# A mixture-of-experts turn on one core: the expert tile is normalised by ScalarE instead of VectorE

## The chip, the cores and the metric

The kernel runs on one core of a Trainium2 chip. The metric is the time of one execution on the device, in microseconds (us). TensorE does matrix products into PSUM, VectorE and ScalarE work element by element on SBUF and PSUM, GpSimd (POOL) on SBUF, and SyncE (SP) issues most of the DMAs. Each engine works through a queue of its own in order and waits on semaphores.

## What is computed

The input x is 8 sequences of 1024 tokens of 256 numbers. The result is x plus two branches on the normalised x: a Mamba block (projection, causal convolution, selective scan, gate, projection, layer norm) and a mixture of eight experts, of which each token uses two. The change lies in the expert branch:

```python
h = jnp.einsum('td,edh->teh', xf, w1) + b1
h = _ln(h, ln1_g, ln1_b)
h = jax.nn.gelu(h, approximate=False)
y = jnp.einsum('teh,ehd->ted', h, w2) + b2
out = jnp.einsum('ted,te->td', y, combine)
out = _ln(out + xf, ln_g, ln_b)
```

Here `_ln` subtracts the mean over the 512 hidden numbers of a token and divides by the root of the variance plus 1e-5, then multiplies by a gain and adds a bias.

## The kernel before

First, tokens are normalised, routed and sorted by expert into blocks of 128 tokens. Then come 136 turns, one for each block. 128 of them are merged with the scan: 16 chunks of 512 time steps, 8 turns to a chunk, each turn with two of the 16 states. A hardware loop goes over 8 batches; its body is written out for the two chunks (`half`) and eight turns (`pr`). The last 8 turns have no scan. At the end the two branches are summed and normalised.

The order of the work is written by hand, for each engine, in the body of that loop, and semaphores join the queues. In turn u the engines do this:

- TensorE (`block.tensor`): transposes the normalised tile (`transpose_h`, L854), forms the next block's hidden layer in `psH` (`up`, L864 and L866), does one projection of the next chunk if the turn has one (`task`, L919, list `TASKS`), spreads C rows (`spread_C`, L883), transposes a block's input (L846), forms the output of the block before (`down`, L874 and L876) and sums states (`add_up`, L892). In the first turn of a chunk there are also the Mamba output projection (`project_out`, L950) and a seed (L903).
- VectorE (`block.vector`): four scans (`scan_of`, L1155), statistics and their aggregate of `psH` (`hidden_stats`, L1176 and L1179), two products with C (`times_C`, L1171), the normalise (`hidden_norm`, L1184), and in some turns the convolution (L1207, L1210), the residue of B and C (L1219, L1225), the step sizes (`finish_dt`, L1230 and L1233), the gate (L1239) or the copy of the Mamba output (L1197).
- ScalarE (`block.scalar`): takes a projection out of PSUM (`take`, L634 to L650), makes four decays for the next turn (`decay_of`, L585), the root of the variance as exp(-0.5 ln(var + eps)) (`hidden_root`, L610 and L612), copies the next block's transposed input (`copy_xT`, L595), loads gelu's table (`with_gelu`, L626), copies an output (`copy_y`, L601), does four gelus (`gelu`, L618) and loads the table of exp and ln (`with_exp`, L623). In some turns the middle part of B and C (L656, L657), softplus (L676, L680), or a silu with its own table load (L661, L671) stands among these.
- GpSimd: two products for the scan's inflow (L484), each turn.

The tile passes from `psH` through `h_norm` (SBUF) and `psT` (PSUM) to `h_T`. There is one buffer of each of the first three, so `up` of the next block waits until the normalise has read `psH` (`norm_done`).

Of the kernel before, what the change touches and what calls it, by code (L numbers as in the profile page):

```python
# [16 lines left out]
ALU = mybir.AluOpType  # L17
ACT = mybir.ActivationFunctionType
# [7 lines left out]
P = 128  # L26
# [54 lines left out]
def build_program(nc, x, W_in, b_in, conv_w, conv_b, W_bc, b_bc, W_dt, b_dt, A_log, D_skip, W_out, b_out,  # L81
# [12 lines left out]
    with ctx:  # L94
        def sb(name, shape, dt=F32):
            return ctx.enter_context(nc.sbuf_tensor(name, shape, dt))

        def pb(name, shape):
            return ctx.enter_context(nc.psum_tensor(name, shape, F32))

        def sem(name):
            return ctx.enter_context(nc.semaphore(name))
# [26 lines left out]
        eps_col = sb("eps_col", [P, 1])  # L129
# [13 lines left out]
        class Carve:  # L143
# [75 lines left out]
        h_norm = sb("h_norm", [P, HIDDEN])  # L219
# [4 lines left out]
        hstats = sb("hstats", [P, 6])  # L224
        hmv = sb("hmv", [P, 2])
        hln = sb("hln", [P, 1])
        held = sb("held", [P, 1])
        hrs = sb("hrs", [P, 1])
        tiles_of, tiles_end, skipped = (sb(f"te{i}", [P, EXPERTS]) for i in range(3))
# [4 lines left out]
        psH = pb("psH", [P, HIDDEN])  # L234
# [7 lines left out]
            xT_loaded ssm_ready gate_ready xpad_free xpad_ready gate_raw gate_done conv_ready xc_ready bc_ready  # L242
            bc_taken bc_rest_ready bc_mid_ready dt_ready bcp_ready soft_taken soft_exp soft_ready dtx_ready seed_done B_stored B_loaded0 B_loaded1 repC_ready
            exp_done dbx_done scan_done hC_done sum_done y_taken yT_ready y_gated out_ready mo_copied mo_stored
            xin_loaded xin_T xT_copied h_ready bn_done var_ready hln_ready rstd_ready norm_done hT_done gelu_done
            y_ready y_copied y_stored pool_consts
            e_bias e_xb e_mamba exn_ready e_chain e_var e_sqrt e_scale e_norm""".split()
        names += [f"{n}{q}" for n in ("ex_in", "ey_in", "e_done", "e_store") for q in range(END_BUFS)]
        S = {n: sem(n) for n in names}
# [277 lines left out]
        def _(act):  # L527
# [79 lines left out]
            def hidden_root(u):  # L607

                act.wait_ge(S["var_ready"], u + 1)
                nc.scalar.activation(hln[:, :], hmv[:, 1:2], ACT.Ln, bias=eps_col[:, 0:1]).then_inc(S["hln_ready"], 1)  # L610
                act.wait_ge(S["hln_ready"], u + 1)
                nc.scalar.activation(hrs[:, :], hln[:, :], ACT.Exp, scale=-0.5).then_inc(S["rstd_ready"], 1)  # L612

            def gelu(u, buf, e):

                act.wait_ge(S["hT_done"], u + 1 + 1)
                for k in range(KH):
                    a = nc.scalar.activation(h_T[:, buf, k, :], psT[:, k * P:(k + 1) * P], ACT.Gelu,  # L618
                                             scale=g1_T[:, bass.ds(e * KH + k, 1)], bias=be1_T[:, bass.ds(e * KH + k, 1)])
                a.then_inc(S["gelu_done"], 1)  # L620
# [80 lines left out]
            with act.Fori(0, BATCH) as b:  # L701
                for half in range(2):
                    for pr in range(PAIRS):
                        c = b * 2 + half
                        u = c * PAIRS + pr
# [28 lines left out]
            with act.Fori(0, (FFN_TURNS - MAMBA_TURNS) // 2) as j:  # L734
                for k in range(2):
                    u = MAMBA_TURNS + j * 2 + k
# [285 lines left out]
        def _(dve):  # L1022
            V = nc.vector
# [121 lines left out]
            def scan_of(u, n, k, half):  # L1145
                s = 2 * u + k
                buf = 2 * (n // 2 % 2) + k
                if k == 0:
                    dve.wait_ge(S["sum_done"], u + 1)
                dve.wait_ge(S["exp_done"], s + 1)  # L1150
                dve.wait_ge(S["dbx_done"], s + 2 + 1)
                for hd in range(KD):

                    start = 0.0 if half == 0 else h_last[:, hd, n:n + 1]
                    a = V.tensor_tensor_scan(h_sb[:, buf, hd], decay[:, k, hd], inflow[:, k, hd], start, ALU.mult, ALU.add)  # L1155
                a.then_inc(S["scan_done"], 1)

            def keep_last(u, n):

                buf = 2 * (n // 2 % 2)  # L1160
                dve.wait_ge(S["scan_done"], 2 * u + 2 + 2)
                chain.mark(V.tensor_copy(h_last[:, :, n:n + 2].rearrange("p h n -> p n h"), h_sb[:, buf:buf + 2, :, CHUNK - 1]))
# [11 lines left out]
            def hidden_stats(u):  # L1174
                dve.wait_ge(S["h_ready"], u + 1)
                V.bn_stats(hstats[:, :], psH[:, :]).then_inc(S["bn_done"], 1)  # L1176
                dve.wait_ge(S["bn_done"], u + 1)
                hold()
                V.bn_aggr(hmv[:, :], hstats[:, :]).then_inc(S["var_ready"], 1)  # L1179

            def hidden_norm(u):
                dve.wait_ge(S["rstd_ready"], u + 1)
                dve.wait_ge(S["hT_done"], u + 1)
                V.tensor_scalar(h_norm[:, :], psH[:, :], hmv[:, 0:1], hrs[:, 0:1], ALU.subtract, ALU.mult  # L1184
                                ).then_inc(S["norm_done"], 1)

            def pad_left(zero):

                if zero:
                    V.memset(xpad[:, :, 0:TAPS - 1], 0.0).then_inc(S["xpad_free"], 1)  # L1190
                else:
                    V.tensor_copy(xpad[:, :, 0:TAPS - 1], xpad[:, :, CHUNK:]).then_inc(S["xpad_free"], 1)
# [23 lines left out]
            def bc_residue(g, par):  # L1216

                dve.wait_ge(S["bc_taken"], g + 1)
                V.tensor_tensor(bc_rest, bc_f, bc_parts[par], ALU.subtract).then_inc(S["bc_rest_ready"], 1)  # L1219
# [86 lines left out]
            with dve.Fori(0, BATCH) as b:  # L1306
                with chain.turn(b, BATCH, 2 * PER_CHUNK + PAIRS):
                    for half in range(2):
                        for pr in range(PAIRS):
                            c = b * 2 + half  # L1310
                            u = c * PAIRS + pr
                            g, ahead = c + 1, 1 - half
                            scan_of(u, pr * 2, 0, half)
                            scan_of(u, pr * 2 + 1, 1, half)
                            if half == 0:
                                keep_last(u, pr * 2)
                            hidden_stats(u)
                            if pr == 1:
                                copy_mo(c)
                            if pr == TASKS.index("bc") + 1:  # L1320
                                bc_residue(g, ahead)
                            times_C(u, pr * 2, 0, half)
                            times_C(u, pr * 2 + 1, 1, half)
                            hidden_norm(u)
                            if pr == 0:
                                gate(c, ahead)
                                pad_left(ahead == 0)
                            if pr in (CONV_TURN - 1, CONV_TURN):
                                convolve(g, pr - CONV_TURN + 1)
                            if pr == TASKS.index("bc") + 1:  # L1330
                                bc_lowest(g, ahead)
                            if pr == DT_TAKEN:
                                finish_dt(g, ahead)
            gate(CHUNKS, 1)
            copy_mo(CHUNKS)
            with dve.Fori(MAMBA_TURNS, FFN_TURNS) as u:
                hidden_stats(u)
                hidden_norm(u)


            dve.wait_ge(S["w_end"], 16 * len(end_loads))
# [84 lines left out]
```

## Time and profile before

| | |
|---|---|
| median of 3 runs | 2176.09 us (2174.19 to 2176.15) |
| profiled execution | 2179.8 us, of which 2178.0 is the span shown in the views |
| TensorE busy | 1475.9 us, 68% of the span |
| VectorE busy | 1752.5 us, 80% |
| ScalarE busy | 1454.1 us, 67% |
| GpSimd busy | 969.0 us, 44% |
| the normalise (L1184) | 136 instructions, 109.7 us, 806 ns each |

The shares are means over stages that are limited by different things: the sorting at the start, the merged turns from about 280 to 1810 us, the eight turns without a scan, and the sum at the end. Which wait ends last in a stage is read from the timeline of that stage.

### The profile page before, as it was taken

Reading aid. Unit: us, or ns where it says so; the run is one execution under the profiler, and the core shown is the slowest. Engines: PE = TensorE matmul, PEld = TensorE weight load, DVE = VectorE, ACT = ScalarE, POOL = GpSimd, SP = SyncE. Lnnn points to the kernel's source line nnn. Section 1 sums busy time; section 2 is a strip of 40 time slices with the busy share of each in tenths; the row PEclk is TensorE's granted clock in tenths of the full one; section 3 lists DMA queues with packets and bytes.
Section 4 is the critical chain, followed back from the end, with each engine's and each line's share of the span. In section 5 each row is a group of like instructions: output and inputs, shape, how many; then the busy total and the mean of one; then the engine's idle time right before and its main releaser. Section 6 shows DMA issues by size and latency. Waiting matters only on the chain.

```text
span 2178.0 us, 30140 instructions
## 1 busy us (share of the span) xinstructions
PE 1475.9 (68%) x6618; PEld 941.7 (43%) x6619; DVE 1752.5 (80%) x2799; ACT 1454.1 (67%) x2532; POOL 969.0 (44%) x608
## 2 busy tenths in 40 slices
PE   4344488888888888888888888888888987300000
PEld 4333155555555555555555555555555554100000
DVE  6444588979898888889888888988888892299999
ACT  3222268878796887879688787968878796433333
POOL 3555644343443434344333433433443340377775
PEclk9999789999999999999999999999999999755555
DMA  6832522222222222222222222222222221344443
GB/s 210 268 120 109 195 72 81 81 72 81 77 87 70 83 72 78 77 78 93 70 81 71 82 73 81 93 70 81 71 82 71 83 92 38 96 130 148 154 153 119
DMA packets 143756, 214.65 MB, mean 99 GB/s; under 512 B 26438, under 2 KB 111814, under 8 KB 143577
## 3 DMA queue, kind: packets, MB, share of 16 engines
q1 hardware_dynamic: 126444, 170.43, 24.1%
q0 software_dynamic: 12288, 33.57, 4.6%
q10 hardware_dynamic: 4848, 8.56, 1.1%
q8 instruction: 79, 1.29, 0.3%
q14 instruction: 97, 0.79, 0.1%
HBM read 147.94 MB, written 64.56 MB: 98 GB/s over the span
## 4 chain that ended last, share of the span: by engine, by line
DVE 35%; PE 24%; issue 20%; ACT 14%; POOL 2%; another core or an unknown queue 2%; DVEq 1%; ACTq 1%; DMA 0%; SPq 0%; POOLq 0%
DVE area L1155 12%; PE psH L864 8%; ACT area L585 7%; PE psB L919 4%; DVE h_norm L1184 4%; PE psT L854 3%; PE psY L950 3%; DVE area L1380 3%; DVE more L1210 3%; DVE area L1171 2%; DVE area L1378 2%; DVE area L1353 2%; DVE hstats L1176 2%; DVE more L1358 2%
## 5 line engine op out<-in xcount | busy, mean ns | idle before, releaser
L484 POOL TENSOR_TENSOR area<-area,more 128x1024 f32<-128x1024 f32 x258 | 607.9, 2378 | 923.4 <-DVE area L1155 921.9
L585 ACT ACTIVATE area<-area,A_sb 128x512 f32<-128x512 f32 x516 | 331.3, 713 | 28.1 <-DVE area L1155 17.6
L1155 DVE TENSOR_TENSOR_SCAN area<-area,h_last 128x512 f32<-128x512 f32 x256 | 325.7, 1333 | 0.3
L864 PE MATMUL psH<-w_sb,ffn_xT 128*128 x548 | 323.2, 722 | 0.6 <-ACT ffn_xT L595 0.6
L1155 DVE TENSOR_TENSOR_SCAN area<-area 128x512 f32<-128x512 f32 x256 | 299.3, 1231 | 20.6 <-POOL area L484 20.3
L1171 DVE TENSOR_TENSOR area<-area,psC 128x1024 f32<-128x1024 f32 x256 | 299.8, 1212 | 6.1 <-PE psC L883 5.7
L874 PE MATMUL psX<-w_sb,h_T 128*128 x1096 | 259.2, 379 | 0.6 <-ACT y_out L601 0.6
L854 PE MATMUL psT<-ident,h_norm 128*128 128x128 f32 x544 | 100.8, 314 | 233.2 <-DVE h_norm L1184 200.9
L618 ACT ACTIVATE h_T<-psT,be_T,g_T 128x128 f32<-128x128 f32 x544 | 204.2, 458 | 77.3 <-PE psT L854 76.1
L892 PE MATMUL psY<-ident,area 128*128 128x128 f32 x2048 | 252.3, 276 | 0.0
L892 PEld LDWEIGHTS psY<-ident,area 128*128 128x128 f32 x2048 | 222.2, 142 | 18.9 <-issue 5.4
L874 PEld LDWEIGHTS psX<-w_sb,h_T 128*128 128x128 f32 x1096 | 197.3, 190 | 22.0 <-issue 0.8
L467 POOL DMA_INDIRECT sorted_x<-area,place x128 | 125.8, 983 | 125.0 <-DVE place L1130 88.3
L1184 DVE TENSOR_SCALAR h_norm<-psH,hmv,hrs 128x512 f32<-128x512 f32 x136 | 109.7, 806 | 85.4 <-ACT hrs L612 85.2
L623 ACT ACT_TABLE_LOAD x137 | 175.8, 1283 | 2.4
L854 PEld LDWEIGHTS psT<-ident,h_norm 128*128 128x128 f32 x544 | 64.7, 153 | 260.6 <-DVE h_norm L1184 204.5
L626 ACT ACT_TABLE_LOAD x136 | 174.5, 1283 | 2.4
L864 PEld LDWEIGHTS psH<-w_sb,ffn_xT 128*128 128x128 f32 x548 | 116.2, 235 | 91.0 <-issue 91.0
L513 POOL DMA_INDIRECT area<-sorted_y,place_y x128 | 123.8, 967 | 55.4 <-issue 29.1
L919 PE MATMUL psB<-area,W_in_sb 128*128 128x512 f32 x272 | 135.0, 619 | 4.7 <-issue 3.2
L1176 DVE BATCH_NORM_STATS2 hstats<-psH 128x6 f32<-128x512 f32 x136 | 92.8, 683 | 38.0 <-PE psH L866 38.0
L760 ACT ACTIVATE more<-more,eps_col 128x4 f32<-128x4 f32 x32 | 9.5, 297 | 162.9 <-issue 139.3
(173 smaller groups left out, 2321.8 us busy)
## 6 DMA issues: line engine op xcount, KB each, us to landing
more<-B_rows_d SPq DMA_DIRECT2D x130, 512.0 KB, 3.9
xin<-sorted_x SPq DMA_DIRECT2D x138, 128.0 KB, 2.0
sorted_y<-y_out SPq DMA_DIRECT2D x138, 128.0 KB, 1.7
area<-xnT_d SPq DMA_DIRECT2D x18, 512.0 KB
mamba_d<-mo_stage SPq DMA_DIRECT2D x17, 512.0 KB, 3.4
area<-L_attn_x SPq DMA_DIRECT2D x8, 1024.0 KB
xnT_d<-w_sb ACTq DMA_DIRECT2D x16, 512.0 KB
w_sb<-L_ffn_w SPq DMA_DIRECT2D x16, 512.0 KB
```

What stands on the lines that cost most here:

```text
L484: pool.tensor_tensor(inflow[:, k], dtx, B_rep[par][:, k].rearrange("p (a t) -> p a t", a=1).to_broadcast([P, KD, CHUNK]), ALU.mult).then_i ...
L585: e = nc.scalar.activation(decay[:, k, hd], dt_sb[par][:, hd], ACT.Exp, scale=A_sb[:, hd, n:n + 1])
L618: a = nc.scalar.activation(h_T[:, buf, k, :], psT[:, k * P:(k + 1) * P], ACT.Gelu, scale=g1_T[:, bass.ds(e * KH + k, 1)], bias=be1_T[:, ba ...
L623: nc.scalar.preload_act_table_set("natural_log_exp_and_others")
L854: m = nc.tensor.transpose(psT[:, k * P:(k + 1) * P], h_norm[:, k * P:(k + 1) * P], ident[:, :])
L864: nc.tensor.matmul(psH[:, :], ffn_xT[:, k, :], w1_sb[:, bass.ds(e, 1), k, :].rearrange("p o h -> p (o h)"), start=(k == 0), stop=False)
L874: nc.tensor.matmul(psX[:, DIM:2 * DIM], h_T[:, buf, k, :], w2_sb[:, bass.ds(e, 1), k, :].rearrange("p o d -> p (o d)"), start=(k == 0), st ...
L892: m = nc.tensor.matmul(psY[:, q * DIM + hd * P:q * DIM + (hd + 1) * P], h_sb[:, 2 * buf + k, hd, q * P:(q + 1) * P], ident[:, :], is_trans ...
L919: m = nc.tensor.matmul(dst, weights[k], src[:, k], start=(k == 0), stop=(k == KD - 1))
L1155: a = V.tensor_tensor_scan(h_sb[:, buf, hd], decay[:, k, hd], inflow[:, k, hd], start, ALU.mult, ALU.add)
L1171: V.tensor_tensor(h, h, psC[:, k * CHUNK:(k + 1) * CHUNK].rearrange("p (a t) -> p a t", a=1) .to_broadcast([P, KD, CHUNK]), ALU.mult).then ...
L1184: V.tensor_scalar(h_norm[:, :], psH[:, :], hmv[:, 0:1], hrs[:, 0:1], ALU.subtract, ALU.mult).then_inc(S["norm_done"], 1)
```

## The change

ScalarE's `hidden_root` goes on after the root. It copies the mean with its sign changed, multiplies that by the root to have a shift, and makes the normalised tile out of PSUM in one instruction as scale times input plus shift. It waits on semaphores between its own dependent instructions and, ahead of the last, for the transposes of the tile before. VectorE's `hidden_norm` is gone, from the merged turns and from the last eight; it keeps the statistics and their aggregate.

```diff
             def hidden_root(u):
 
                 act.wait_ge(S["var_ready"], u + 1)
-                nc.scalar.activation(hln[:, :], hmv[:, 1:2], ACT.Ln, bias=eps_col[:, 0:1]).then_inc(S["hln_ready"], 1)
+                nc.scalar.activation(hln[:, :], hmv[:, 1:2], ACT.Ln, bias=eps_col[:, 0:1])
+                nc.scalar.activation(hnm[:, :], hmv[:, 0:1], ACT.Copy, scale=-1.0).then_inc(S["hln_ready"], 1)
                 act.wait_ge(S["hln_ready"], u + 1)
                 nc.scalar.activation(hrs[:, :], hln[:, :], ACT.Exp, scale=-0.5).then_inc(S["rstd_ready"], 1)
+                act.wait_ge(S["rstd_ready"], u + 1)
+                nc.scalar.activation(hsh[:, :], hnm[:, :], ACT.Copy, scale=hrs[:, 0:1]).then_inc(S["shift_ready"], 1)
+                act.wait_ge(S["shift_ready"], u + 1)
+                act.wait_ge(S["hT_done"], u + 1)
+                nc.scalar.activation(h_norm[:, :], psH[:, :], ACT.Identity, scale=hrs[:, 0:1], bias=hsh[:, 0:1]
+                                     ).then_inc(S["norm_done"], 1)
...
-            def hidden_norm(u):
-                dve.wait_ge(S["rstd_ready"], u + 1)
-                dve.wait_ge(S["hT_done"], u + 1)
-                V.tensor_scalar(h_norm[:, :], psH[:, :], hmv[:, 0:1], hrs[:, 0:1], ALU.subtract, ALU.mult
-                                ).then_inc(S["norm_done"], 1)
...
                             times_C(u, pr * 2, 0, half)
                             times_C(u, pr * 2 + 1, 1, half)
-                            hidden_norm(u)
...
             with dve.Fori(MAMBA_TURNS, FFN_TURNS) as u:
                 hidden_stats(u)
-                hidden_norm(u)
```

On ScalarE, in the merged turn that takes a time-step projection (L649, L650 before; L658, L659 in the changed file), the queue before reads, from the decays to gelu's table load:

```order
L585 ACTIVATE area<-area,A_sb 128x512 x2
L610 ACTIVATE hln<-hmv,eps_col 128x1
L612 ACTIVATE hrs<-hln 128x1
L589 REGISTER_ALU
L595 ACTIVATE ffn_xT<-psX 128x256
L626 ACT_TABLE_LOAD
```

and in the changed kernel, where all line numbers have moved:

```order
L587 ACTIVATE area<-area,A_sb 128x512 x2
L612 ACTIVATE hln<-hmv,eps_col 128x1
L613 ACTIVATE hnm<-hmv 128x1
L615 ACTIVATE hrs<-hln 128x1
L617 ACTIVATE hsh<-hnm,hrs 128x1
L620 ACTIVATE h_norm<-psH,hsh,hrs 128x512
L591 REGISTER_ALU
L597 ACTIVATE ffn_xT<-psX 128x256
L635 ACT_TABLE_LOAD
```

Three instructions now stand between the decays and the copy of the next block's input (`ffn_xT`), and the tile is written here.

On VectorE, in the next turn of the same chunk, which ends in the step sizes (L1230 before, L1233 after), the queue before reads, from the last two scans on:

```order
L1155 SCALAR_TENSOR_TENSOR area<-area 128x512 x2
L1162 COPY h_last<-area 128x2x2
L1176 BN_STATS hstats<-psH 128x6
L1029 MEMSET held 128x1
L1179 BN_AGGR hmv<-hstats 128x2
L69 REGISTER_ALU
L1171 TENSOR_TENSOR area<-area,psC 128x1024 x2
L1184 TENSOR_SCALAR h_norm<-psH,hmv,hrs 128x512
L1230 TENSOR_TENSOR area<-area,more 128x1024
```

and after:

```order
L1164 SCALAR_TENSOR_TENSOR area<-area 128x512 x2
L1171 COPY h_last<-area 128x2x2
L1185 BN_STATS hstats<-psH 128x6
L1038 MEMSET held 128x1
L1188 BN_AGGR hmv<-hstats 128x2
L69 REGISTER_ALU
L1180 TENSOR_TENSOR area<-area,psC 128x1024 x2
L1233 TENSOR_TENSOR area<-area,more 128x1024
```

Here the step sizes follow the products with C with nothing between them.

## Rows read from the trace of the kernel before

**Rows 1.** Windows: stretch, length, busy us of five engines, TensorE's clock, DMA.

```profile
380.00:1800.00 1420.00, 1212.95 (x5538) 760.66 (x5537) 1237.93 (x1472) 1139.31 (x1955) 560.24 (x239) 0.95 0.24 79
```

**Rows 2.** Waits of VectorE: who for whom, us in total, times, longest.

```profile
DVE h_norm L1184 <- ACT hrs L612: 85.2, 62, 2.3
```

**Rows 3.** Timeline, TensorE: start, length, line, tile, idle time before and its releaser.

```profile
1050.87 1.11 PE L854 MATMUL psT<-ident,h_norm 128*128 128x128 f32 x4 [4.64 <-issue]
...
1066.39 0.60 PE L854 MATMUL psT<-ident,h_norm 128*128 128x128 f32 x4
...
1135.51 0.92 PE L854 MATMUL psT<-ident,h_norm 128*128 128x128 f32 x4 [3.62 <-DVE h_norm L1184]
...
1139.51 0.39 PE L866 MATMUL psH<-b_rows,ones_bf 3*128 x1
...
1146.70 0.65 PE L854 MATMUL psT<-ident,h_norm 128*128 128x128 f32 x4 [0.75 <-DVE h_norm L1184]
...
1149.01 0.39 PE L866 MATMUL psH<-b_rows,ones_bf 3*128 x1
...
1160.78 0.60 PE L854 MATMUL psT<-ident,h_norm 128*128 128x128 f32 x4
...
1214.37 0.66 PE L854 MATMUL psT<-ident,h_norm 128*128 128x128 f32 x4 [0.57 <-DVE h_norm L1184]
...
1227.03 0.66 PE L854 MATMUL psT<-ident,h_norm 128*128 128x128 f32 x4 [3.56 <-DVE h_norm L1184]
```

**Rows 4.** Timeline, ScalarE, odd chunk, from the third to the last turn.

```profile
1174.64 1.28 ACT L661 ACT_TABLE_LOAD   x1 [1.32 <-DVE more L1210]
...
1181.35 0.28 ACT L610 ACTIVATE hln<-hmv,eps_col 128x1 f32<-128x1 f32 x1
...
1193.59 0.38 ACT L595 ACTIVATE ffn_xT<-psX 128x256 f32<-128x256 f32 x1
...
1195.15 1.28 ACT L626 ACT_TABLE_LOAD   x1
...
1203.76 0.38 ACT L595 ACTIVATE ffn_xT<-psX 128x256 f32<-128x256 f32 x1
...
1207.25 1.28 ACT L623 ACT_TABLE_LOAD   x1
1209.34 0.69 ACT L649 ACTIVATE more<-psB,b_dt_sb 128x512 f32<-128x512 f32 x1 [0.81 <-PE psB L919]
1209.93 0.68 ACT L650 ACTIVATE area<-psB,b_dt_sb 128x512 f32<-128x512 f32 x1
...
1212.95 0.28 ACT L610 ACTIVATE hln<-hmv,eps_col 128x1 f32<-128x1 f32 x1
1213.27 0.20 ACT L612 ACTIVATE hrs<-hln 128x1 f32<-128x1 f32 x1
1213.43 0.38 ACT L595 ACTIVATE ffn_xT<-psX 128x256 f32<-128x256 f32 x1
...
1224.47 0.28 ACT L610 ACTIVATE hln<-hmv,eps_col 128x1 f32<-128x1 f32 x1
```

**Rows 5.** Timeline, VectorE, the normalise of turn 14 of that batch.

```profile
1213.51 0.81 DVE L1184 TENSOR_SCALAR h_norm<-psH,hmv,hrs 128x512 f32<-128x512 f32 x1 [0.30 <-ACT hrs L612]
```

**Rows 6.** Timeline, ScalarE, turns 6 to 10 of that batch.

```profile
1121.86 0.38 ACT L595 ACTIVATE ffn_xT<-psX 128x256 f32<-128x256 f32 x1
...
1132.65 0.28 ACT L610 ACTIVATE hln<-hmv,eps_col 128x1 f32<-128x1 f32 x1
...
1145.21 0.28 ACT L610 ACTIVATE hln<-hmv,eps_col 128x1 f32<-128x1 f32 x1
...
1158.26 0.28 ACT L610 ACTIVATE hln<-hmv,eps_col 128x1 f32<-128x1 f32 x1
...
1168.44 0.28 ACT L610 ACTIVATE hln<-hmv,eps_col 128x1 f32<-128x1 f32 x1
```

**Rows 7.** Timeline, ScalarE, one of the eight turns without a scan.

```profile
1838.49 0.38 ACT L595 ACTIVATE ffn_xT<-psX 128x256 f32<-128x256 f32 x1 [1.48 <-PE psX L876]
```

## What I predict

> **What bounds the kernel now.** I began with the busy times per stretch. From 380 to 1800 us, which is nearly all of the 128 merged turns, VectorE is busy 1237.93 of 1420 us (87%), ScalarE 1139.31 (80%) and TensorE 1212.95 (85%) at a mean granted clock of 0.95 [rows 1]. No engine is full, so the question is who waits for whom. In the view of waits, VectorE stands idle ahead of the normalise for 85.2 us, in 62 of 136 turns, until ScalarE's root is there [rows 2]: in these turns it is not VectorE that sets when the normalise runs. Then I followed the timeline of one batch (two chunks, 16 turns, numbered 0 to 15), as the trace shows it from 1050.87 us on. Four moments are used below: T is where TensorE starts the four transposes of the normalised tile (L854), H where ScalarE starts the logarithm (L610), N where the normalise ends, and C the time from H to N. The reader is to see three kinds of turn in [rows 3].
>
> - TensorE alone sets T1 and T9: their transposes have no idle time before them, because the output projection, the next input projection and the seed are queued ahead. T8 to T9 is 160.78 - 146.70 = 14.08 us (times less 1000). T0 to T1 is 15.52, the same work with a slower start.
> - T0 follows an idle stretch of 4.64 us that is put down to issue, at the loop's end, and not to the normalise.
> - In all other turns T waits for the normalise.
>
> In turn 14 the chain is: H 1212.95, logarithm 0.28, root from 1213.27 for 0.20 [rows 4], VectorE's normalise 1213.51 for 0.81 [rows 5], transposes at 1214.37 [rows 3]. So C is now 1214.32 - 1212.95 = 1.37, and T is N + 0.05.
>
> **The change part by part.** It takes the 0.81 us normalise out of VectorE's queue, 136 times, and puts three instructions and four waits into ScalarE's, between the root and the copy of the next tile (L595).
>
> *New C.* No row shows the three new instructions; the nearest price them. Logarithm 0.28. The negated mean is a 128x1 instruction without a pointer operand, like the root: 0.20, of which 0.05 overlaps (L612 and L595 overlap by 0.04, L649 and L650 by 0.10), so 0.15. Root 0.20. The shift has a pointer operand, like the logarithm: 0.28. The normalise reads 512 elements of PSUM like L649, which has one pointer and takes 0.69; a second pointer is worth logarithm less root, 0.08, so 0.77. Between dependent instructions lie 0.04 (1213.23 to 1213.27), three times [rows 4]. The sum is 0.28 + 0.15 + 0.20 + 0.28 + 0.77 + 0.12 = 1.80. Lower bound: the copy costs 0.10, pointers nothing (0.20 and 0.69): 1.59. Upper bound: the copy 0.20, the normalise 0.85 with the second pointer twice as dear, the handovers 0.08 each: 0.28 + 0.20 + 0.20 + 0.28 + 0.85 + 0.24 = 2.05. I take 1.80, since two of its five parts stand in the rows as they are.
>
> The Trainium skill (ScalarE: Activation LUTs, section "What ACT_TABLE_LOAD costs") gives 186 ns plus 0.833 ns per element, 93 ns more for each pointer operand, and an overlap of 93 ns back to back. The logarithm's 0.28 and root's 0.20 agree with it nearly. Worked out from it, an estimate, C is 0.28 + 0.09 + 0.19 + 0.28 + 0.80 + 0.12 = 1.76, which makes the sum below +9 instead of +14. The same page's "Rules for kernel authors" says to put add and multiply on VectorE; here 0.81 stands against 0.77, so engine speed decides nothing, only whose queue pays.
>
> *The turns after.* ScalarE's queue runs in order, so in turns that it sets, N to N is the sum of its work with no gaps. From the rows of turns in which it did not wait [rows 4]:
> - copy of the next tile to the end of the second table load: 1203.76 to 1207.25 plus 1.28 = 4.77; it starts 0.04 before N ends, so N + 4.73;
> - a time-step projection's two reads and four decays up to H: 1209.34 to 1212.95 = 3.61; a second read by itself adds 1209.93 - 1209.34 = 0.59;
> - gelu's end through the convolution's silu, with its extra table load, up to the next H: 1174.64 to 1181.35 = 6.71;
> - the middle B/C parts: 1193.59 to 1195.15 against 0.40 ordinarily, 1.16 extra.
>
> For those turns after:
> - T1 to N2: T9 to H10 is 1168.44 - 1160.78 = 7.66 [rows 3, 6], since the projection that ScalarE waits for is unmoved: + 1.80 = 9.46.
> - N2 to N3, with the silu behind the gelu, which ends 1207.25 - 1203.76 = 3.49 after the copy's start: -0.04 + 3.49 + 6.71 + 1.80 = 11.96.
> - N3 to N4, the gate's silu (same shape and load) and the B/C reads: 0.59 more, 12.55.
> - N4 to N5: 4.73 + 1.16 + 0.01 + 3.61 + 1.80 = 11.31.
> - N5 to N6: 4.73 + 0.01 + 3.61 + 1.80 = 10.15.
> - N6 to N7, softplus, VectorE's two additions behind it, scans, decays: copy to H is 1132.65 - 1121.86 = 10.79 [rows 6], so 12.55. In the odd chunk 1224.47 - 1213.43 = 11.04 [rows 4], so 12.80.
>
> T1 to T7: 9.46 + 11.96 + 12.55 + 11.31 + 10.15 + 12.55 + 0.05 = 68.03; before 1135.51 - 1066.39 = 69.12 [rows 3]: -1.09. This chunk gains because VectorE's lateness after the projection and the B/C residue held the normalise back.
> T7 to T8: H8 is 9.70 after T7 [rows 6], + 1.80 + 0.05 = 11.55; before 11.19: +0.36.
> T8 to T9: H9 is 11.56 after T8, + 1.85 = 13.41, still under 14.08: free. T15 to the next T0, and T0 to T1, are free in the same way: by the row of H8 the normalise comes 9.70 + 1.80 = 11.5 after T15, ahead of the stretch at the loop's end, and T0 to T1 is 15.52 of TensorE's own.
> T9 to T15: the same list with 12.80: 68.28; before 1227.03 - 1160.78 = 66.25: +2.03.
>
> A batch comes to -1.09 + 0.36 + 2.03 = +1.30, eight batches to +10.4. In the last 8 turns, without a scan, H stands behind a copy that waited 1.48 us for TensorE [rows 7], so all is one chain and each pays 1.80 - 1.37 = 0.43: +3.4. Sum +13.8, on the profiled execution's 2179.8 us (span 2178.0): 2193.6. The median of the runs lies 3.7 lower, so I forecast 2176.1 + 13.8 = 2190.
>
> *What I cost at nothing.* VectorE's 0.81 and its 85.2 us of waiting: once gone, its scans start earlier, but the next decays are queued on ScalarE behind gelu and a table load, so the scans wait or lie idle there. If this cover were absent, 128 x 0.81 = 104 us would come off. The transposes still find the previous gelu done, and gelu at N + 2 finds the transposes done at N + 0.7, so ScalarE's wait for them goes. Behind the new waits on ScalarE stand the copy L595 and the table load; the up-projection needs the copy at N + 0.7 and has it at N + 0.34. At N + 4.73 the time-step projection has just arrived: it came at 1209.34, which is N13 + 4.69 (in turn 14 the copy starts 0.48 after H, so 0.89 before N; N13 is 1203.76 + 0.89 = 1204.65), so the old wait of 0.81 vanishes. No DMA is added or moved in its queue; SP's tile loads and stores wait for the same transposes and copies as before.
>
> **The rivals.**
> - *A cheaper chain makes it faster.* C counts in 13 of 16 turns of a batch and in the 8 last: 13 x 8 + 8 = 112 times. The gain breaks even at C = 1.80 - 13.8/112 = 1.68 and is 9.7 us at the lower bound 1.59: 2166. It would need pointer operands to be free, against the logarithm's 0.28. Chance 0.09.
> - *VectorE was the bound.* If the 87% [rows 1] meant that VectorE's queue sets every merged turn, each would lose 0.81 us: 2176 - 104 = 2072. Against it stand the 62 waits for ScalarE's root [rows 2] and T1 and T9, which TensorE sets: 0.03. The Trainium skill (Perfetto Trace Analysis, "Optimizing Scalar/DVE Operations") says that offloading to ScalarE may make sense if VectorE is saturated; by the waits it is not.
> - *TensorE's clock on the path, for better.* T7's transposes follow 3.62 us of idleness, and up to the end of L866 the stretch takes 1139.90 - 1135.51 = 4.39; T8's, after 0.75, takes 1149.40 - 1146.70 = 2.70 [rows 3], work at the 1.2 GHz level in the one and at 2.4 in the other. The slow ones at T7 and T15 hold up the copy of the sums. New positions could spare some: 1.69 x 16 = 27 us at most, 2163. Partly so, it would eat the loss: no change, 0.17; wholly so, 0.06.
> - *The clock, for worse.* N4 to N5 is 11.31 where TensorE has about 9.1 of work (N13 to N14 is 9.67, of which it idled 0.57 [rows 3]), so it idles some 2.2 us ahead of T5 and T13, and no row has such a turn. If the clock falls there, the time-step projection is 1.69 later and ScalarE waits 1.65 in two turns of 16: +26, 2216. Chance 0.11.
>
> **How the numbers follow.** The forecast, 2181 to 2206, has 0.54; within it the new C moves the time by 1.1 us per 0.01. My measure of no change is 0.2%, 4.4 us, about what a measurement of this kernel can tell. Faster, 0.18: the three gains. Same, 0.17: the clock giving most of it back. Slower, 0.65: the forecast and the clock for worse. The range is 2169 to 2215: it cuts off VectorE as the bound, most of the two cheaper cases and what lies above one extra fall of the clock.
>
> **What would show it.** Right: C at 1.7 to 1.9; VectorE's busy time 110 us less; ScalarE's 150 to 175 more, its waits for TensorE's transposes near nothing; T7 some 1.1 us earlier after T1, T15 some 2.0 us later after T9; T1 and T9 with no idle time before them. Wrong: if VectorE's scans turn out late in ordinary turns, if the normalise takes under 0.65 or over 0.9 us, or if the even chunk loses too.

## The result and the profile after

The changed kernel takes 2201.55 us (median of 6 runs, 2198.77 to 2205.68) against 2174.83 us for the kernel before (6 runs beside it, 2169.51 to 2176.15). The ratio is 1.0131, with a 95% interval of 1.0114 to 1.0148: slower, by about twice what was forecast. One further execution of the changed kernel took 7966.58 us; it is outside the median, and its cause is not known. The profiled execution took 2203.46 us with a span of 2201.6 us, so 23.7 us more than the profiled one before; it is this pair that the trace can explain.

The first two parts of the page after, busy time by engine and the start of the chain that ended last, show whose queue now sets the pace:

```profile
PE 1484.8 (67%) x6618; PEld 940.2 (43%) x6619; DVE 1706.8 (78%) x2663; ACT 1595.0 (72%) x2940; POOL 966.9 (44%) x608
...
ACT 31%; PE 29%; issue 17%; DVE 15%; POOL 3%; another core or an unknown queue 2%; ACTq 1%; DVEq 1%; DMA 0%; SPq 0%; POOLq 0%
```

The same parts of the page before:

```profile
PE 1475.9 (68%) x6618; PEld 941.7 (43%) x6619; DVE 1752.5 (80%) x2799; ACT 1454.1 (67%) x2532; POOL 969.0 (44%) x608
...
DVE 35%; PE 24%; issue 20%; ACT 14%; POOL 2%; another core or an unknown queue 2%; DVEq 1%; ACTq 1%; DMA 0%; SPq 0%; POOLq 0%
```

On the chain, VectorE falls from 35 to 15% and ScalarE rises from 14 to 31%. ScalarE is 140.9 us busier, VectorE 45.7 less. The windows of after (as in [rows 1], then two stretches of 4 us that are used further down) and its waits:

```profile
380.00:1800.00 1420.00, 1206.32 (x5471) 749.59 (x5470) 1189.76 (x1337) 1245.25 (x2283) 550.66 (x236) 0.94 0.24 77
1315.40:1319.40 4.00, 3.96 (x10) 1.49 (x11) 4.00 (x4) 3.95 (x8) 0.24 (x1) 0.67 0.15 49
1123.90:1127.90 4.00, 3.97 (x12) 1.84 (x13) 4.00 (x4) 3.95 (x8) 0.11 (x1) 1.00 0.16 52
```

```profile
PE psT L863 <- ACT h_norm L620: 217.9, 113, 4.0
...
DVE area L1233 <- ACT more L689: 76.3, 16, 5.1
DVE hstats L1185 <- PE psH L875: 71.5, 14, 7.4
...
ACT h_T L627 <- PE psT L863: 15.4, 7, 3.0
```

Three waits of the kernel before that answer to the last three:

```profile
ACT h_T L618 <- PE psT L854: 76.1, 75, 3.9
...
DVE hstats L1176 <- PE psH L866: 38.0, 14, 4.6
...
DVE area L1230 <- ACT more L680: 25.1, 16, 1.6
```

VectorE's wait of [rows 2] is gone, and VectorE waits elsewhere: 76.3 us for the softplus (25.1 before) and 71.5 us for the up-projection (38.0 before). ScalarE's wait for the transposes is down to 15.4 us in 7 turns (76.1 us in 75 before).

The new instructions, as groups (busy us, mean ns of one, idle before), and then ScalarE's timeline around the normalise of turn 14, which answers to [rows 4]:

```profile
L620 ACT ACTIVATE h_norm<-psH,hsh,hrs 128x512 f32<-128x512 f32 x136 | 105.8, 778 | 4.5
...
L617 ACT ACTIVATE hsh<-hnm,hrs 128x1 f32<-128x1 f32 x136 | 40.1, 295 | 4.4
...
L613 ACT ACTIVATE hnm<-hmv 128x1 f32<-128x1 f32 x136 | 25.8, 190 | 0.0
```

```profile
1223.10 0.69 ACT L658 ACTIVATE more<-psB,b_dt_sb 128x512 f32<-128x512 f32 x1 [1.63 <-PE psB L928]
...
1226.71 0.28 ACT L612 ACTIVATE hln<-hmv,eps_col 128x1 f32<-128x1 f32 x1
1226.89 0.19 ACT L613 ACTIVATE hnm<-hmv 128x1 f32<-128x1 f32 x1
1227.12 0.20 ACT L615 ACTIVATE hrs<-hln 128x1 f32<-128x1 f32 x1
1227.35 0.29 ACT L617 ACTIVATE hsh<-hnm,hrs 128x1 f32<-128x1 f32 x1
1227.68 0.78 ACT L620 ACTIVATE h_norm<-psH,hsh,hrs 128x512 f32<-128x512 f32 x1
1228.36 0.38 ACT L597 ACTIVATE ffn_xT<-psX 128x256 f32<-128x256 f32 x1
```

C, from the start of the logarithm to the end of the normalise, is 1228.46 - 1226.71 = 1.75 us; 1.80 was taken. The first row shows a wait that the forecast held to be gone: ScalarE stands 1.63 us for the time-step projection. To see why, here are TensorE's rows at T4 and T5 in two batches (T: the transposes, L863; behind them the matmuls of the up-projection, L873, which L875 ends):

```profile
1112.47 1.12 PE L863 MATMUL psT<-ident,h_norm 128*128 128x128 f32 x4 [3.34 <-ACT h_norm L620]
1113.38 2.86 PE L873 MATMUL psH<-w_sb,ffn_xT 128*128 x4
1116.17 0.39 PE L875 MATMUL psH<-b_rows,ones_bf 3*128 x1
...
1123.93 0.66 PE L863 MATMUL psT<-ident,h_norm 128*128 128x128 f32 x4 [0.96 <-ACT h_norm L620]
1124.42 1.88 PE L873 MATMUL psH<-w_sb,ffn_xT 128*128 x4
...
1133.98 0.66 PE L863 MATMUL psT<-ident,h_norm 128*128 128x128 f32 x4 [0.96 <-ACT h_norm L620]
...
1304.11 0.66 PE L863 MATMUL psT<-ident,h_norm 128*128 128x128 f32 x4 [1.73 <-ACT h_norm L620]
1304.60 1.88 PE L873 MATMUL psH<-w_sb,ffn_xT 128*128 x4
1306.41 0.39 PE L875 MATMUL psH<-b_rows,ones_bf 3*128 x1
...
1315.44 0.66 PE L863 MATMUL psT<-ident,h_norm 128*128 128x128 f32 x4 [2.24 <-ACT h_norm L620]
1315.93 2.82 PE L873 MATMUL psH<-w_sb,ffn_xT 128*128 x4
...
1327.10 0.66 PE L863 MATMUL psT<-ident,h_norm 128*128 128x128 f32 x4 [0.96 <-ACT h_norm L620]
```

In the first batch turn 4 is slow (transposes 1.12, up-projection 2.86) and turn 5 fast: T5 to T6 is 1133.98 - 1123.93 = 10.05. In the second, turn 4 is fast (0.66, 1.88), TensorE idles 2.24 before T5, and in turn 5 the same four matmuls take 2.82: T5 to T6 is 11.66, 1.61 more. The two windows above are these two turns 5: a granted clock of 1.00 in the one and 0.67 in the other, that is, all at the higher level (2.4 GHz) and partly at the lower (1.2 GHz). Such an idle stretch does not always bring a slow turn. In another batch TensorE idles as long ahead of T13, and turn 13 is fast:

```profile
830.63 0.66 PE L863 MATMUL psT<-ident,h_norm 128*128 128x128 f32 x4 [2.23 <-ACT h_norm L620]
831.12 1.88 PE L873 MATMUL psH<-w_sb,ffn_xT 128*128 x4
```

The intervals between the starts of the transposes, means over the 8 batches of either trace, in us:

| from turn | before | forecast | after |
|---|---|---|---|
| 0 | 15.75 | no change | 16.23 |
| 1 | 10.29 | 9.51 | 9.42 |
| 2 | 11.90 | 11.96 | 11.84 |
| 3 | 13.41 | 12.55 | 12.41 |
| 4 | 11.23 | 11.31 | 11.43 |
| 5 | 9.67 | 10.15 | 10.05 in 4 batches, 11.66 in 4 |
| 6 | 12.71 | 12.55 | 12.43 |
| 7 | 11.16 | 11.55 | 11.45 |
| 8 | 14.08 | 14.08 | 14.07 |
| 9 | 10.22 | 9.51 | 9.43 |
| 10 | 12.14 | 11.96 | 11.84 |
| 11 | 11.55 | 12.55 | 12.41 |
| 12 | 10.00 | 11.31 | 11.42 |
| 13 | 9.67 | 10.15 | 10.05 in 4 batches, 11.66 in 4 |
| 14 | 12.66 | 12.80 | 12.67 |
| 15 | 15.22 | no change | 14.98 |

(The forecasts from turns 1 and 9 are its 9.46, which ends at the normalise, plus the 0.05 to the transposes.) Added up over 8 batches, the merged turns lose 16.8 us. Of this 2 turns x 4 batches x 1.61 = 12.9 us are the slow turns 5 and 13. Of the 3.9 us that are left, 1.9 lie in the intervals from turns 0 and 15, which the forecast held free (+3.9 and -2.0), and 2.0 in those from turns 1 to 14, ScalarE's longer queue, where 10.4 were forecast with C at 1.80 (8 x 13 places x 0.05 = 5.2 less with 1.75). The last 8 turns lose 5.2 us (3.4 forecast), among them one slow turn. The merged turns begin 1.95 us later, which no step of the change explains. The sum is 24.0 against 23.6 of the spans.

### The profile page after: what moved, and what is told of

Same layout as the page of the kernel before. It is cut to its first block, busy times and chain, and to the rows that moved or that the text cites. A ratio compares the mean times of both kernels' runs of the same rounds, so it can differ in the third digit from the quotient of the medians.

```text
span 2201.6 us, 30412 instructions
## 1 busy us (share of the span) xinstructions
PE 1484.8 (67%) x6618; PEld 940.2 (43%) x6619; DVE 1706.8 (78%) x2663; ACT 1595.0 (72%) x2940; POOL 966.9 (44%) x608
## 4 chain that ended last, share of the span: by engine, by line
ACT 31%; PE 29%; issue 17%; DVE 15%; POOL 3%; another core or an unknown queue 2%; ACTq 1%; DVEq 1%; DMA 0%; POOLq 0%; SPq 0%
ACT area L587 12%; PE psH L873 9%; PE psB L928 5%; DVE area L1164 4%; PE psY L901 3%; PE psY L959 3%; PE psT L863 3%; DVE area L1381 2%; ACT h_norm L620 2%; ACT h_T L627 2%; PE psX L883 2%; DVE area L1379 2%; ACT hsh L617 2%; ACT L632 2%
## 5 line engine op out<-in xcount | busy, mean ns | idle before, releaser
L1164 DVE TENSOR_TENSOR_SCAN area<-area,h_last 128x512 f32<-128x512 f32 x256 | 345.0, 1408 | 13.3 <-PE psY L901 13.1
L1164 DVE TENSOR_TENSOR_SCAN area<-area 128x512 f32<-128x512 f32 x256 | 317.8, 1302 | 32.2 <-PE psY L901 13.3
L873 PE MATMUL psH<-w_sb,ffn_xT 128*128 x548 | 326.8, 729 | 0.6 <-ACT ffn_xT L597 0.6
L863 PE MATMUL psT<-ident,h_norm 128*128 128x128 f32 x544 | 98.6, 309 | 246.2 <-ACT h_norm L620 217.9
L627 ACT ACTIVATE h_T<-psT,be_T,g_T 128x128 f32<-128x128 f32 x544 | 204.3, 462 | 15.8 <-PE psT L863 15.4
L863 PEld LDWEIGHTS psT<-ident,h_norm 128*128 128x128 f32 x544 | 63.8, 152 | 273.6 <-ACT h_norm L620 218.1
L873 PEld LDWEIGHTS psH<-w_sb,ffn_xT 128*128 128x128 f32 x548 | 114.1, 230 | 89.8 <-issue 89.8
L1185 DVE BATCH_NORM_STATS2 hstats<-psH 128x6 f32<-128x512 f32 x136 | 92.8, 682 | 71.5 <-PE psH L875 71.5
L620 ACT ACTIVATE h_norm<-psH,hsh,hrs 128x512 f32<-128x512 f32 x136 | 105.8, 778 | 4.5
```

Of the source, the lines that this page charges most:

```text
L863: m = nc.tensor.transpose(psT[:, k * P:(k + 1) * P], h_norm[:, k * P:(k + 1) * P], ident[:, :])
L873: nc.tensor.matmul(psH[:, :], ffn_xT[:, k, :], w1_sb[:, bass.ds(e, 1), k, :].rearrange("p o h -> p (o h)"), start=(k == 0), stop=False)
```

## The experiments

The theory after the result: ScalarE's queue and C set the intervals, as the sum has it, and the greater part of the loss is the slow turns 5 and 13. The rivals: VectorE's relief or a new lateness elsewhere makes the time; or the copy and shift do. In all edits below, repeated input transposes write the same values again; they fill TensorE's idle time ahead of the next turn's transposes. Each ratio is to the kernel before, run beside the edited one; its median was 2175.88, 2181.49 or 2179.19 us on the three chips used, so ratios are the surer comparison between experiments.

**1. Fill the idle time ahead of turns 5 and 13.** After, with the input transposes of a later tile (u + 2) done six times in turns 4 and 12:

```
-                        transpose_x(u + 2)
+                        transpose_x(u + 2, 6 if pr == 4 else 1)
```

> The changed kernel, with TensorE's two input transposes of turns 4 and 12 of a batch done six times instead of once (same values, some 1.2 us more work there). It fills the 2.2 us that TensorE idles ahead of T5 and T13. Theory (ScalarE's queue plus a fall of TensorE's clock after that idleness): the up-projection behind T5 and T13 takes 2.7 us in all 8 batches, T5 to T6 and T13 to T14 are 10.05 everywhere instead of 11.66 in half of them, and the time falls by about 13 us, to some 2189. Rival (the 11.66 comes from ScalarE's own queue or from VectorE): the 11.66 stay and the time stays at 2201 or grows by a few us.

Measured: 2179.59 us, ratio to before 1.0021 (1.0006 to 1.0036), where the change alone stands at 1.0131. Its TensorE rows at T12 and T13, to be read beside those at T4 and T5 above:

```profile
1178.79 0.66 PE L863 MATMUL psT<-ident,h_norm 128*128 128x128 f32 x4 [1.73 <-ACT h_norm L620]
1179.29 1.88 PE L873 MATMUL psH<-w_sb,ffn_xT 128*128 x4
...
1190.12 0.66 PE L863 MATMUL psT<-ident,h_norm 128*128 128x128 f32 x4 [1.14 <-ACT h_norm L620]
1190.61 1.88 PE L873 MATMUL psH<-w_sb,ffn_xT 128*128 x4
...
1200.18 0.66 PE L863 MATMUL psT<-ident,h_norm 128*128 128x128 f32 x4 [0.96 <-ACT h_norm L620]
```

Turn 12 is fast with 1.73 idle before it, as turn 4 of the second batch above; but ahead of T13 only 1.14 is idle, and the up-projection takes 1.88. The interval from turn 13 is 1200.18 - 1190.12 = 10.06, and so it is from turns 5 and 13 of all 8 batches; none is at 11.66. More work on TensorE made the kernel faster, so the slow turns were on the path. The gain is more than their 12.9 us, and more than the 13 expected: turns 7 and 0 were slow in 3 of 8 batches each where they had been in all (from turn 7: 10.57 instead of 11.45; from turn 0: 14.77 instead of 16.23). These numbers are those of the profiled execution, which at 2170.07 us was the fastest of the seven (up to 2184.47); the median fell by 22 us (24 by the ratios), the profiled merged turns by 33. Ahead of T7 TensorE idled 3.32 us in every batch, so the idle time alone does not decide which turn is slow; what else does is open.

**2. The control: the same filling in the kernel before.**

> Control: the kernel before with the filling of turns 4 and 12 that brought the changed kernel down. TensorE idles only 0.57 and 0.93 us there and its clock does not fall at T5 or T13, so the theory gives nothing back and up to 0.65 + 0.3 us a batch of delay: 2175 to 2184. If the filling helps in itself (another effect of the repeated transposes), 2155 to 2165.

Measured: 2175.86 us, ratio 0.9975 (0.9961 to 0.9989). The interval from turn 5 stays at 9.62. The filling is worth 0.25% where turns 5 and 13 were not slow, against 1.1% (1.0131 to 1.0021) in the changed kernel. That it is not nothing comes from the loop's end: the interval from turn 15 falls from 15.22 to 13.78, 11.5 us in all, though turn 15 is slow in 7 of 8 batches as before; TensorE idles 2.9 to 3.4 us ahead of T0, put down to issue, instead of 4.4 to 4.8. The intervals from turns 4 and 12 grow by 0.42 and 0.46. Why more instructions shorten the idle time at the loop's end is not shown.

**3. The same for turns 7 and 15.** The kernel before, with the input transposes of turns 6 and 14 done eleven times; and after, with both fillings:

```
-                        transpose_x(u + 2)
+                        transpose_x(u + 2, 11 if pr == 6 else 1)
```

> The kernel before, with TensorE's two input transposes of turns 6 and 14 done eleven times instead of once (same values, some 2.5 us more work there), so that of the 3.6 us that TensorE idles ahead of T7 and T15 about 1.1 are left. Theory (the up-projection behind T7 and T15 runs at the lower clock after the idleness, and the copy of the sums waits for it): the up-projection takes 2.7 instead of 4.2 to 4.4, T7 to T8 falls from 11.18 to 9.5 and T15 to T0 by as much, up to 27 us in all: 2149 to 2160. Rival (these two turns are set by softplus, scans and decays, the clock is off the path): 2174 to 2180.

> The changed kernel with both fillings, turns 4 and 12 six times, turns 6 and 14 eleven times. If the clock's falls are what the changed kernel pays beyond ScalarE's sum, T5 to T6 and T13 to T14 are 10.05 and T7 to T8 is 9.9 everywhere, and the time is about 13 + 27 below the changed kernel: 2160 to 2170, against 2180 with the first filling alone. If the fall of the run with the first filling was more than that by luck of position, no more than 2175 to 2180.

Measured: before filled 2155.56 us, ratio 0.9882 (0.9865 to 0.9898); after filled 2157.08 us, 0.9889 (0.9872 to 0.9906). T7 of the filled kernel before, which answers to T7 in [rows 3]:

```profile
1118.37 0.66 PE L854 MATMUL psT<-ident,h_norm 128*128 128x128 f32 x4 [1.44 <-DVE h_norm L1184]
1118.86 1.88 PE L864 MATMUL psH<-w_sb,ffn_xT 128*128 x4
1120.68 0.38 PE L866 MATMUL psH<-b_rows,ones_bf 3*128 x1
```

The stretch from T7 to the end of L866 is now 1121.06 - 1118.37 = 2.69 instead of 4.39, and the interval from turn 7 falls from 11.16 to 9.49. The granted clock is 1.00 from 1118.3 to 1121.1 us, where it was 0.61 from 1135.5 to 1139.9 in the kernel before. So the slow turn 7 was on the path before the change, too, at 13.4 us in all. From turn 15 the interval falls by 2.24, more than the 1.45 that the stretch from T15 to the end of L866 is shorter; part of these 17.9 us is the loop's end, as in the control. The changed kernel with both fillings came out under its expectation of 2160 to 2170.

With turns 5, 7, 13 and 15 all fast, the two kernels cannot be told apart. This does not show that the normalise on ScalarE costs nothing. In the filled kernel before, turn 4 is still slow in 7 of 8 batches, and the interval from it is 11.26 there and 9.67 in the eighth; in the filled changed kernel ScalarE's queue takes 11.32 where turn 4 is fast and hides most of a slow one (11.46 to 11.58). The one kernel pays at turn 4 for the clock, the other for its queue.

**4. The negated mean back on VectorE**, so that C is shorter by one instruction of ScalarE; alone, and with both fillings:

```
-                nc.scalar.activation(hnm[:, :], hmv[:, 0:1], ACT.Copy, scale=-1.0).then_inc(S["hln_ready"], 1)
...
-                V.bn_aggr(hmv[:, :], hstats[:, :]).then_inc(S["var_ready"], 1)
+                V.bn_aggr(hmv[:, :], hstats[:, :]).then_inc(S["mv_ready"], 1)
+                dve.wait_ge(S["mv_ready"], u + 1)
+                V.tensor_scalar(hnm[:, :], hmv[:, 0:1], -1.0, None, ALU.mult).then_inc(S["var_ready"], 1)
```

> The changed kernel, with the negated mean made by VectorE behind the aggregate, so that ScalarE has one instruction less between H and N. Theory (ScalarE's in-order queue sets 13 of 16 turns and the last eight): C falls by the copy's 0.09 to 0.12, and the time by 112 times that, 10 to 13 us, to about 2190, give or take what TensorE's clock makes of the new positions. Rival (VectorE's small instruction delays the statistics by 0.2 and that is what N waits for): no change or up to 5 us slower.

> The changed kernel with both fillings and the negated mean on VectorE. With the clock's falls filled, C is the only thing that the second edit touches, 0.09 us in 112 places: 10 us below the run with both fillings, some 0.5% of the kernel before. If the clock was what the negated mean gained earlier, no difference from the run with both fillings.

Measured: 2184.37 us, ratio 1.0043 (1.0027 to 1.0060); with the fillings 2144.85 us, 0.9855 (0.9837 to 0.9873) against 0.9889 without this edit. ScalarE's rows in turn 14 of the first:

```profile
1210.89 0.28 ACT L612 ACTIVATE hln<-hmv,eps_col 128x1 f32<-128x1 f32 x1
1211.21 0.20 ACT L614 ACTIVATE hrs<-hln 128x1 f32<-128x1 f32 x1
1211.44 0.30 ACT L616 ACTIVATE hsh<-hnm,hrs 128x1 f32<-128x1 f32 x1
1211.77 0.78 ACT L619 ACTIVATE h_norm<-psH,hsh,hrs 128x512 f32<-128x512 f32 x1
```

C is 1212.55 - 1210.89 = 1.66, so 0.09 less, and the intervals that ScalarE sets are each 0.07 to 0.10 shorter (from turn 3 12.32, from turn 6 12.33). Over 112 places that is some 10 us, about what the pair with the fillings shows (0.0034 of 2180 is 7; the intervals of the two ratios just meet). Without the fillings it gave 17 us (19 by the ratios), some 6 of them because turn 13 is then fast in all 8 batches (9.96) and only turn 5 is slow in 4. Why turn 13 is fast is open: TensorE idles 2.14 us ahead of T13 in four of these batches, and just as long ahead of T5 in the four where turn 5 is slow.

**5. Only ScalarE's load, without the relief.** The kernel before, with the three instructions added to ScalarE in the merged turns, on constants and into unused space; VectorE still normalises:

```
+                    nc.scalar.activation(hnm[:, :], eps_col[:, :], ACT.Copy, scale=-1.0)
+                    act.wait_ge(S["rstd_ready"], u + 1)
+                    nc.scalar.activation(hsh[:, :], eps_col[:, :], ACT.Copy, scale=hrs[:, 0:1]).then_inc(S["shift_ready"], 1)
+                    act.wait_ge(S["shift_ready"], u + 1)
+                    nc.scalar.activation(area[:, TILES * DIM - HIDDEN:], w1_sb[:, 0, 0, :], ACT.Identity, scale=hrs[:, 0:1], bias=hsh[:, 0:1])
```

> The kernel before, VectorE normalises, with the same three instructions added to ScalarE's queue behind the root of each merged turn, on constants and into unused space, so that nobody waits for their result. Theory (what costs is room in ScalarE's queue): N comes at H + 1.37 as before, but H moves as in the changed kernel; T4 to T5 and T12 to T13 near 11.3, T5 to T6 near 10.1, and the time is 2195 to 2210. Rival (what costs is the longer chain from H to N, ScalarE has 20% idle time to take the load): 2175 to 2182.

Measured: 2240.24 us, ratio 1.0298 (1.0279 to 1.0316): far slower than both theories had it, so both expectations missed. VectorE's rows in turn 12 of this kernel show what they left out:

```profile
1223.17 2.59 DVE L1227 TENSOR_TENSOR more<-more 96x512 f32<-96x512 f32 x1 [1.91 <-ACT more L653]
1225.69 2.33 DVE L1179 TENSOR_TENSOR area<-area,psC 128x1024 f32<-128x1024 f32 x2
1227.95 0.80 DVE L1192 TENSOR_SCALAR h_norm<-psH,hmv,hrs 128x512 f32<-128x512 f32 x1
```

The residue waits 1.91 for a read of ScalarE's that the load has made late, the products with C stand behind the residue, and the normalise behind them. The root began at 1225.81 and lasted 0.20, but the normalise starts only at 1227.95. The interval from turn 11 is 13.89 (11.55 before, 12.41 after the change). From turns 6 and 14 it is 13.81 and 13.75, from turn 12 11.24. From turns 1 to 3 it is as before; there ScalarE had time, since it waits for VectorE's convolution ahead of the silu. So the load by itself costs 58 us in the merged turns (the intervals added up as above), where the change costs 16.8; some 41 us lie between them. In this kernel the normalise starts 1.2 to 1.9 us after the root's end in turns 2, 4, 7, 10, 12 and 15, behind other work of VectorE's (0.03 or 0.04 in turns 1, 5, 6, 8, 9, 13 and 14); after the change it starts within 0.04 of the shift in every turn. By these rows, what is earned is a place in the queue. Its price is argued from the difference of two sums, in which slow turns stand too (turn 12 is slow in all 8 batches here, in none before); no run moves VectorE's normalise forward in its own queue.

**6. Only VectorE's relief taken back.** After, with an instruction of nearly the normalise's length on VectorE where the normalise stood:

```
+                            V.bn_stats(hstats2[:, :], w1_sb[:, 0, 0, :])
```

> The changed kernel, with a statistics instruction of 0.68 us on constants in VectorE's queue at the place where the normalise stood. Theory (VectorE is not what N waits for once ScalarE normalises): the intervals between T stay as in the changed kernel, the time within 4 us of 2201. Rival (the relief of VectorE is worth something on the path, and it is what shortens T1 to T2 and T9 to T10): 128 turns times up to 0.68, some 20 to 87 us slower than the changed kernel.

Measured: 2202.48 us, ratio 1.0116 (1.0094 to 1.0138), as after the change. The added group:

```profile
L1328 DVE BATCH_NORM_STATS2 hstats<-w_sb 128x6 f32<-128x512 f32 x128 | 87.8, 686 | 0.0
```

87.8 us more of VectorE's time leave the intervals from turns 1 to 3 at 9.43, 11.83 and 12.41: VectorE's time itself is worth nothing here. The Trainium skill (Perfetto Trace Analysis, section "Optimizing Scalar/DVE Operations") says that offloading from VectorE to ScalarE may make sense if VectorE is saturated; experiment 6 agrees with it: VectorE, busy 87% of the stretch before [rows 1], was not what bound the turns, and its relief gained nothing.

**7. The normalise on ScalarE only where it helps.** In the table above the change wins mainly from turns 1, 3, 6 and 9 and loses from 4, 5, 7 and 11 to 13. So the engine is chosen by turn; first ScalarE in turns 2, 3, 4 and 10, where the intervals from 1, 2, 3 and 9 end:

```
+ON_SCALAR = ((2, 3, 4), (2,))
...
-                            hidden_norm(u)
+                            if pr not in ON_SCALAR[half]:
+                                hidden_norm(u)
```

> Each engine where it was quicker: ScalarE normalises in turns 2, 3, 4 and 10 of a batch, VectorE in all others and in the last eight. By the measured intervals: T1 to T2 and T9 to T10 9.43 (10.29 and 10.22 before), T3 to T4 12.4 (13.41), T4 to T5 10.95 (11.2), T10 to T11 near 11.5 (12.14), the others as before: 3.5 us a batch, 28 in all, about 2147. Rival (VectorE's normalise in turn 5 or 11 is late again, as its scans and products shift): 2160 to 2175.

Measured: 2182.95 us, ratio 1.0016 (0.9995 to 1.0037): no gain, and the expectation missed. Its interval from turn 2 is 12.71. The row on ScalarE in turn 2:

```profile
888.40 1.28 ACT L674 ACT_TABLE_LOAD   x1 [0.90 <-DVE more L1224]
```

The load for the convolution's silu waits 0.90 for VectorE's convolution, which stands behind VectorE's normalise of turn 1. ScalarE's later normalise in turn 2 pays for VectorE's in turn 1. So the next two kernels put turns 1 and 7 of either half on ScalarE as well, `((1, 2, 3, 4, 7), (1, 2, 7))`; the second of them also does the input transposes of turns 6 and 14 eight times.

> As the first mixed kernel, but ScalarE also normalises turns 1 and 9, which TensorE sets, and 7 and 15: ScalarE in turns 1, 2, 3, 4, 7, 9, 10 and 15 of a batch, VectorE in the others. Theory (turns 2 and 10 lost their gain because VectorE's normalise of turn 1 kept the convolution late): T2 to T3 falls from 12.7 to 11.8 and T10 to T11 from 12.9 to 11.5, and T6 to T7 and T14 to T15, where the normalise no longer stands behind the products with C, fall by 0.8 to 1.0: about 4 us a batch, 2140 to 2155 by the run of before on its chip. Rival (the convolution is not what ScalarE waits for): T2 to T3 stays at 12.7, 2165 to 2180.

> The same, with TensorE's input transposes of turns 6 and 14 done eight times (same values). If placement and TensorE's clock add up, T7 to T8 is 9.5 and T15 to T0 1.7 less on top: 2110 to 2130, below all kernels so far. If VectorE or ScalarE becomes late where the clock gained, 2135 to 2150.

Measured: 2144.76 us, ratio 0.9848 (0.9832 to 0.9865), and with the filling 2121.55 us, 0.9742 (0.9725 to 0.9758), the fastest of all. From turn 2 the interval is back at 11.84, from turns 5 and 13 it is 9.67 and 9.68, from turns 6 and 14 11.65 and 11.89. The windows of the fastest:

```profile
380.00:1800.00 1420.00, 1243.54 (x5930) 793.23 (x5929) 1229.03 (x1442) 1234.55 (x2200) 562.01 (x239) 0.97 0.25 80
```

TensorE, VectorE and ScalarE are within 15 us of each other. Not all of the gain is the placement's: without the filling the merged turns are 41.2 us shorter than before, of which 10.8 lie in the interval from turn 15, fast in 6 of 8 batches, while turn 12, slow in 6, takes 7.8 back. One size was off: with turn 7 fast in all batches the interval from it is 10.30 and not near 9.5.

## Why the prediction was right in its sign and half of its size

- **New C.** 1.80 taken, 1.75 measured: negated mean 0.19, shift 0.29, normalise 0.78, and the copy begins 0.10 before the logarithm's row ends, where 0.05 was taken. The Trainium skill's figures (ScalarE: Activation LUTs, section "What ACT_TABLE_LOAD costs"), from which 1.76 had been worked out, agree with these rows to within 0.02 or so.
- **The turns after.** Of the intervals that the sum gave, all but those of the slow turns 5 and 13 came within 0.15 us, 0.05 of which is C: from turn 3 12.41 for 12.55, from turn 6 12.43 for 12.55, from turn 10 11.84 for 11.96. That one chunk would gain and the other lose also came: from T1 to T7 -0.8 us a batch (-1.09 forecast), from T9 to T15 +2.4 (+2.03). The sum of ScalarE's work in its order was the right model of the merged turns.
- **The step that failed** is the one that gives N5 to N6 as 10.15, in either chunk, with nothing for the clock; the fall ahead of T5 and T13 stood apart as a rival, all or nothing, with 26 us and a chance of 0.11. It came in half of the batches, at 1.61 us each (1.65 forecast), 12.9 us in all: the mechanism and the price of the rival were right, the way it was weighed was not. Ahead of the slow turns TensorE idled 2.24 and 2.23 (2.2 forecast). What was not seen is that the idle time ahead of T5 depends on whether turn 4 was slow: in the first batch above turn 4 took 1.40 longer than in the second (1116.56 - 1112.47 = 4.09 against 1306.80 - 1304.11 = 2.69), and with that only 0.96 was idle ahead of T5. Nor does the idle time decide alone: of the nine turns 5 and 13 behind 2.23 or 2.24 us of it, one is fast. That the fall came in half of the batches only, and the time so stayed inside 2181 to 2206, was luck: in all of them it would have been 12.9 us more, some 2214.
- **What was costed at nothing.** VectorE's time was rightly nothing (experiment 6). But the reason given, that scans have cover, is not all of it: it is the normalise's place behind VectorE's residue, products and convolution that the change removes, and experiment 5 shows in which turns it stood there. The wait of 0.81 for the time-step projection does vanish where turn 5 or 13 is fast, and is 1.63 or 1.67 where it is slow. T0 to T1 and T15 to the next T0 were held free and came out at +3.9 and -2.0 us in all; turn 0 is slow in all batches of either trace, in four of the changed kernel's for 5.05 us or more.
- **VectorE 110 us less.** It is 45.7 less: the 109.7 us of the normalise are gone, but scans took 345.0 and 317.8 us instead of 325.7 and 299.3, and other groups, too, lengthened; why is not shown. It cost nothing, for the same reason.
- **ScalarE 150 to 175 more.** It is 140.9 more. The three new groups sum to 171.7 us, but their rows overlap their neighbours': the negated mean begins 0.10 before the logarithm ends, and the next copy 0.10 before the normalise does.
- **The last 8 turns.** 5.2 us for 3.4. The first was slower than before (transposes to the end of the up-projection 5.06, before 4.39), and one more was slow (3.75 instead of 2.70); the other five intervals are each 0.38 or 0.39 longer, as 1.75 - 1.37 = 0.38 has it.
- **Left open.** The 1.95 us before the merged turns, and why the measured medians are 26.7 us apart where the two profiled spans are 23.6; and what, beside the idle time ahead, decides which turn is slow.

## What to carry to other kernels

Where engines run in-order queues, cost a moved instruction by what stands before and behind it in either queue: here 88 us of VectorE's time were worth nothing, while some 41 us lie between the added load alone and the change, which also gave the normalise another place in the queue. Then look at each idle stretch of TensorE that the new order makes or lengthens, and give the slower clock behind it a price and a chance of its own, turn by turn. An operation that two engines can do need not go to one of them throughout: by turn, the same change went from 1.3% slower to 1.5% faster, and to 2.6% with a filled stretch.

## What the runs showed of the hardware

- Slow turns alternate. In the trace after, in each of the 8 batches either turn 4 is slow and turns 3 and 5 are fast, or turns 3 and 5 are slow and turn 4 is fast (transposes to the end of the up-projection 3.85 to 4.39 us where a turn is slow, 2.69 or 2.70 where it is fast). Turns 11 to 13 do the same in 7 of 8. A slow turn keeps TensorE busy longer and leaves less idle time before the next (1.65 to 1.73 us instead of 3.34 ahead of T4, 0.96 instead of 2.23 ahead of T5), and that one then runs at the higher level.
- An idle stretch was there ahead of every slow turn, but did not always bring one. In the thirteen traces, of turns 1 to 15 of all batches, none of the 1075 with less than 1.9 us of idle time ahead of their transposes is slow (over 3.5 us to the end of the up-projection); of the 485 with more, 397 are.
- Redundant work on TensorE made a kernel faster, by 1.2% in the kernel before (0.9882). At turn 7 it kept the granted clock at its higher level (1.00, where it had been 0.61); a part at the loop's end is not explained.
- The normalise's form took 778 ns from PSUM (after) and 815 ns from SBUF (experiment 5):

```profile
L620 ACT ACTIVATE area<-w_sb,hsh,hrs 128x512 f32<-128x512 f32 x128 | 104.3, 815 | 4.3
```
